# Edge pairs of a graph network fetched to SBUF once, ahead of the two edge passes

## The edit

All pairs go to one tile `pairs_all` in SBUF, ahead of the passes: 105 turns' worth and then 140 turns' worth issued by SP during the sort, and the last 158 turns' worth by ACT during the first product, four transfers of 128 pairs to a turn as before. One DVE instruction computes all of `lane_all` after the first product. In both passes ACT copies a turn's four index columns from `pairs_all` to the index ring, and POOL's gather waits for that copy. SP issues only the four attribute loads. In ACT's program the lags of the other steps rise, so that the copy stands four turns ahead of them.

```diff
+PAIR_TURNS = (0, 105, 245, Q)
...
-        src_all = sbuf("src_all", [P, T], I32, mid)
-        lane_all = sbuf("lane_all", [P, T], F32, mid)
+        pairs_all = sbuf("pairs_all", [P, T, 2], I32, mid)
...
+        def fetch_pairs(eng, engine, k):
+
+            with eng.Fori(PAIR_TURNS[k], PAIR_TURNS[k + 1]) as q:
+                for j, row in enumerate(rows_of(q, engine)):
+                    eng.dma_start(pairs_all[:, dyn(q * G + j, 1), :], pairs_h[dyn(row, P), :]).then_inc(pairs_in[k].sem, 16)
...
                     sp.dma_start(starts_h.rearrange("(p j) c -> p (j c)", p=P),
                                  zeros[:, 0:TT * 3 // P]).then_inc(starts_zero.sem, 16)
+                    fetch_pairs(sp, SP, 0)
                     sp.wait_ge(ends_out.sem, 1)
...
                     sp.dma_start(part_at[:, :], part_tile[:, :].rearrange("o (p k) -> o p k", k=KC))\
                         .then_inc(part_at_in.sem, 16)
+                    fetch_pairs(sp, SP, 1)
                     at, cur = sorted_in[0]
                     sp.wait_ge(sorted_step.sem, at)
                     sp.dma_start(keys_h.rearrange("(p j) c -> p (j c)", p=P), keys[cur]).then_inc(keys_out.sem, 16)
...
+                @block.scalar
+                def _(a):
+                    fetch_pairs(a, ACTE, 2)
+
                 @block.tensor
                 def _(pe):
                     multiply_panels(pe, ring, nodes, 3 * D + 1, ps, 0, (0, 0, 1), lambda k, c, pair: None)
...
                         past(sp, rows_used, q - (GPI - 1))
-                        if first:
-                            past(sp, src_kept, q - (GPI - 1))
-                            past(sp, fields, q - (GPI - 1))
-                            for j, row in enumerate(rows_of(q)):
-                                sp.dma_start(idx_ring[:, r, j, :], pairs_h[dyn(row, P), :])\
-                                    .then_inc(idx_ready[r].sem, 16)
-                        else:
-                            sp.dma_start(idx_ring[:, r, :, 0], src_all[:, dyn(q * G, G)])\
-                                .then_inc(idx_ready[r].sem, 16)
-                        for j, row in enumerate(rows_of(q)):
+                        for j, row in enumerate(rows_of(q, SP)):
...
+                def stage(a, q, turn, r):
+
+                    past(a, rows_used, q - (GPI - 1))
+                    a.activation(idx_ring[:, r, :], pairs_all[:, dyn(q * G, G), 0], ACT.Copy).then_inc(idx_kept.sem, 1)
...
-                        g.wait_ge(idx_ready[r].sem, base[idx_ready[r]] + (turn + 1) * (16 * (G if first else 1)))
+                        past(g, idx_kept, q + 1)
...
-                        if first:
-                            v.wait_ge(idx_ready[r].sem, base[idx_ready[r]] + (turn + 1) * (16 * G))
-                            cs = dyn(q * G, G)
-                            v.tensor_tensor(lane_all[:, cs], idx_ring[:, r, :, 1], tile_node[:, cs],
-                                            ALU.subtract).then_inc(fields.sem, 1)
-                            past(v, fields, q + 1)
...
-                            past(a, gate1, q - 2)
...
-                        turns(a, [(tanh, 3), (gelu, 2), (keep, 0)])
+                        turns(a, [(tanh, 5), (gelu, 4), (lambda q, t, r: stage(a, q, t, r), 0)])
...
-                        turns(a, [(lambda q, t, r: keep_attrT(a, q, t, r, KB, edge_mm), 0), (relu, 1)])
+                        turns(a, [(lambda q, t, r: keep_attrT(a, q, t, r, KB, edge_mm), 4), (relu, 5),
+                                  (lambda q, t, r: stage(a, q, t, r), 0)])
...
         mean_layer()
+        lane_all = sbuf("lane_all", [P, T], F32, mid)
...
+                for k in range(3):
+                    v.wait_ge(pairs_in[k].sem, 16 * G * (PAIR_TURNS[k + 1] - PAIR_TURNS[k]))
+                v.tensor_tensor(lane_all[:, :], pairs_all[:, :, 1], tile_node[:, :], ALU.subtract).then_inc(vec.sem, 1)
```

More of the change, by code:

```diff
@@ L257, in graph_kernel @@
         scatter_go = sem("scatter_go")
-        idx_ready = [sem(f"idx_ready{k}") for k in range(GPI)]
+        pairs_in = [sem(f"pairs_in{k}") for k in range(3)]
+        idx_kept = sem("idx_kept")
         attr_ready = [sem(f"attr_ready{k}") for k in range(GPI)]
@@ L265, in graph_kernel @@
         gathered = [sem(f"gathered{k}") for k in range(GPI)]
-        src_kept = sem("src_kept")
-        fields = sem("fields")
         hot = sem("hot")
@@ L323, in dyn, with rows_of @@
             return bass.ds(start, n)
+        def rows_of(q, engine):
+            return nc.values_load_multi_w_load_instructions(
+                tile_row[0:1, dyn(q * G, G)], [engine], min_val=0, max_val=PADDED,
+                skip_runtime_bounds_check_because="clamped to the last tile's row")[1]
+        def fetch_pairs(eng, engine, k):
+            with eng.Fori(PAIR_TURNS[k], PAIR_TURNS[k + 1]) as q:
+                for j, row in enumerate(rows_of(q, engine)):
+                    eng.dma_start(pairs_all[:, dyn(q * G + j, 1), :], pairs_h[dyn(row, P), :]).then_inc(pairs_in[k].sem, 16)
         sort_ctx = ExitStack()
@@ L695, in graph_kernel @@
                 sign = stmp("sign", [P, 8])
-                before2 = src_all[0:NB, 0:NB].bitcast(F32)
-                ones2 = src_all[0:NB, NB:2 * NB].bitcast(F32)
+                before2 = stmp("before2", [NB, NB])
+                ones2 = stmp("ones2", [NB, NB])
                 ones_w = stmp("ones_w", [NB, NW])
@@ L1654, in edge_pass @@
         def edge_pass(kind, table, width):
-            first = kind == "gated"
             ctx = ExitStack()
@@ L1670, in edge_pass @@
                 attr_ring = tmp("attr_ring", [P, GPI, G, EA if kind == "gated" else KB])
-                idx_ring = tmp("idx_ring", [P, GPI, G, 2 if first else 1], I32)
+                idx_ring = tmp("idx_ring", [P, GPI, G], I32)
                 if kind == "gated":
@@ L1686, in edge_pass @@
                     msg = tmp("msg", [P, 3, G, D])
-                base = {s: s.n for s in (idx_ready + attr_ready + gathered + [gather_go, fields, src_kept, hot, summed, added,
+                base = {s: s.n for s in (attr_ready + gathered + [gather_go, idx_kept, hot, summed, added,
                                                                 attrT, attrT_kept, edge_mm, edge_used, edge_act,
@@ L1699, in _ @@
                 def _(sp):
-                    if first:
+                    if kind == "gated":
                         sp.wait_ge(copied.sem, 16 * COPIES)
[L1703 to L1706, removed]
                     def load(q, turn, r):
                         past(sp, rows_used, q - (GPI - 1))
-                        if first:
-                            past(sp, src_kept, q - (GPI - 1))
-                            past(sp, fields, q - (GPI - 1))
-                            for j, row in enumerate(rows_of(q)):
-                                sp.dma_start(idx_ring[:, r, j, :], pairs_h[dyn(row, P), :])\
-                                    .then_inc(idx_ready[r].sem, 16)
-                        else:
-                            sp.dma_start(idx_ring[:, r, :, 0], src_all[:, dyn(q * G, G)])\
-                                .then_inc(idx_ready[r].sem, 16)
-                        for j, row in enumerate(rows_of(q)):
+                        for j, row in enumerate(rows_of(q, SP)):
                             if kind == "gated":
@@ L1739, in gather @@
                     def gather(q, turn, r):
-                        g.wait_ge(idx_ready[r].sem, base[idx_ready[r]] + (turn + 1) * (16 * (G if first else 1)))
+                        past(g, idx_kept, q + 1)
                         g.sem_inc(gather_go.sem, 1)
                         for j in range(G):
-                            idx = idx_ring[:, r, j, 0:1]
+                            idx = idx_ring[:, r, j:j + 1]
                             g.indirect_dma_start(
@@ L1926, in edge_pass @@
                     uses = len(range(r, Q, GPI))
-                    idx_ready[r].n += 16 * uses * (G if first else 1)
                     attr_ready[r].n += 16 * uses * G
                     gathered[r].n += 16 * uses * G
-                for s in (gather_go, hot, summed):
+                for s in (gather_go, idx_kept, hot, summed):
                     s.n += Q
                 added.n += T
-                if first:
-                    fields.n += Q
-                    src_kept.n += Q
                 for s in (attrT_kept, edge_mm, edge_used, edge_act):
@@ L1970, in _ @@
                 chain(v, vec, v.tensor_scalar(half_gb2[:, :], gb2[:, :], 0.5, None, ALU.mult))
+                for k in range(3):
+                    v.wait_ge(pairs_in[k].sem, 16 * G * (PAIR_TURNS[k + 1] - PAIR_TURNS[k]))
+                v.tensor_tensor(lane_all[:, :], pairs_all[:, :, 1], tile_node[:, :], ALU.subtract).then_inc(vec.sem, 1)
+                vec.n += 1
                 v.wait_ge(act.sem, 1)
```

## What the kernel has to compute

```python
def mean_layer(x, src, dst, W, b):                      # layer 0
    return segment_sum(x[src] @ W + b, dst) / clip(degree, 1)

def gated_layer(x, src, dst, edge_attr_32, ...):        # layer 1
    edge_input = concatenate([x[src], edge_attr_32], -1)
    messages = gelu(edge_input @ mW1 + mb1) @ mW2 + mb2
    gates = sigmoid(gelu(edge_input @ gW1 + gb1) @ gW2 + gb2)
    aggregated = segment_sum(messages * gates, dst)
    ...                                                 # node update, layernorm

def filter_layer(x, src, dst, edge_attr_17, ...):       # layer 2
    h = relu(edge_attr_17 @ W1.T + b1)
    agg = segment_sum((h @ W2.T + b2) * x[src], dst)
    return relu(x @ Ws.T + bs + agg @ Wn.T + bn)

# layer 3: three graph convolutions.  Each layer: x = x + layer(relu(layernorm(x)))
```

## Baseline

| what | value |
|---|---|
| median of 3 runs | 9560.7 us (9544.59 to 9572.21) |
| profiled execution: time, span | 9547.78 us, 9546.0 us |
| PE busy | 6156.4 us (64%) |
| DVE busy | 4842.9 us (51%) |
| POOL busy | 3221.4 us (34%) |
| ACT busy | 1776.4 us (19%) |
| mean granted clock of PE | 0.696 |

### One profiled run, no edit

The page is one execution under the profiler, slowest core; times in us unless marked ns, Lnnn a source line. Parts: engine busy times, 40 slices in busy tenths (PEclk is TensorE's granted clock), DMA queues, the critical chain, the costliest instruction groups (busy, mean ns, idle before and its releaser), DMA issues. The chain is left out here.

```text
span 9546.0 us, 148104 instructions
## 1 busy us (share of the span) xinstructions
PE 6156.4 (64%) x29799; PEld 4255.9 (45%) x29800; DVE 4842.9 (51%) x20045; ACT 1776.4 (19%) x3492; POOL 3221.4 (34%) x3353
## 2 busy tenths in 40 slices
PE   1512666678545455445455548888878788879999
PEld 0511333356333333333333325555555555568777
DVE  6887999942455555555555543333333333332222
ACT  0002666610211111111111111111111111100000
POOL 0003000000455545545445425555555555500000
PEclk9975555579766666776666666666566666669999
DMA  1051222245322222222222312222222222226666
GB/s 35 1 183 39 75 75 75 75 166 203 73 61 61 61 60 62 61 61 62 60 61 62 61 24 34 35 34 35 34 35 36 35 34 35 34 96 260 240 242 235
DMA packets 1052830, 765.90 MB, mean 80 GB/s; under 512 B 869013, under 2 KB 978277, under 8 KB 1033206
## 3 DMA queue, kind: packets, MB, share of 16 engines
q1 hardware_dynamic: 897158, 511.13, 18.6%
q0 software_dynamic: 131808, 243.11, 10.9%
q10 hardware_dynamic: 23776, 10.58, 0.4%
HBM read 659.36 MB, written 143.22 MB: 84 GB/s over the span
## 5 line engine op out<-in xcount | busy, mean ns | idle before, releaser
L1745 POOL DMA_INDIRECT rows<-node_rows_wide,idx_ring x1612 | 1536.4, 953 | 1524.8 <-DMA idx_ring<-sorted_pairs 1054.7
L1745 POOL DMA_INDIRECT rows<-node_rows,idx_ring x1612 | 1525.4, 946 | 1193.9 <-DMA idx_ring<-src_all 704.0
L1794 PE MATMUL ps_sum<-hots,act_ring 128*97 128x128 f32 x3224 | 702.6, 387 | 1514.0 <-DVE accT L1788 931.7
L1794 PEld LDWEIGHTS ps_sum<-hots,act_ring 128*97 128x97 f32 x3224 | 579.5, 243 | 1863.4 <-DVE accT L1788 1653.0
L1782 DVE TENSOR_SCALAR hots<-iota,lane_all 128x128 f32<-128x128 f32 x1612 | 462.3, 288 | 1797.1 <-remote 1250.1
L1794 PE MATMUL ps_sum<-hots,msg 128*96 128x128 f32 x3224 | 717.1, 396 | 434.2 <-DVE hots L1782 246.1
L1321 PE MATMUL ps_conv<-conv_rows,adj_ring 128*128 128x288 bf16 x7497 | 943.1, 288 | 47.7 <-DMA adj_ring<-adjacency 26.0
L1821 PE MATMUL ps_e<-w1e,aT 128*128 128x384 f32 x1612 | 922.3, 716 | 26.0 <-DVE aT L1856 26.0
L1099 PE MATMUL ps_blocks<-dst_hot,src_hot 128*128 128x256 bf16 x2792 | 659.6, 417 | 411.0 <-ACT ps_blocks L1120 287.4
L1788 DVE TENSOR_TENSOR accT<-accT,ps_sum 97x128 f32 (+1 forms) x3224 | 905.8, 281 | 11.3 <-DVE accT L1788 5.2
L1321 PEld LDWEIGHTS ps_conv<-conv_rows,adj_ring 128*128 128x128 f16 x7497 | 738.7, 99 | 236.8 <-issue 26.8
(11 more groups left out here) (323 smaller groups left out, 6537.7 us busy)
## 6 DMA issues: line engine op xcount, KB each, us to landing
adj_ring<-adjacency SPq DMA_DIRECT2D x144, 2176.0 KB, 7.8
adjacency<-panels SPq DMA_DIRECT2D x588, 128.0 KB, 1.7
idx_ring<-sorted_pairs SPq DMA_DIRECT2D x1612, 1.0 KB
attr_ring<-sorted_attr SPq DMA_DIRECT2D x1612, 16.0 KB
rows<-node_rows_wide,idx_ring POOLq DMA_INDIRECT x1612
attr_ring<-sorted_attr SPq DMA_DIRECT2D x1612, 8.5 KB
rows<-node_rows,idx_ring POOLq DMA_INDIRECT x1612
sorted_attr<-in_edge_attr SPq DMA_DIRECT2D x5, 5000.0 KB
```

Of the source, the lines that this page charges most:

```text
L1745: g.indirect_dma_start(out=rows[:, r, j, 0:width], out_offset=None, in_=table, in_offset=bass.IndirectOffsetOnAxis(ap=idx, axis=0)).then_i ...
L1794: last = pe.matmul(ps_sum[0:M, r % 2, j, :], what(r, j), hots[:, r % 2, j, :], start=True, stop=True)
```

## Expected

The prediction took SP's issuing to bound the gated pass, with the filter turn 82% PE-busy: 9561 less 825 (gated) less 255 (filter) plus 70 (exposed fetches) gives 8550 us, between 8180 and 9000.

## Timing with the edit

Slower: a run takes 1.4% more time than it did.

The changed kernel takes 9681.92 us (median of 6 runs, 9674.5 to 9692.7); the kernel before took 9546.37 us (median of 6 runs, 9539.13 to 9572.21). The ratio is 1.0137, 95% interval 1.0124 to 1.0151: slower by 1.4%.

The account below looks back on a forecast made before the run.

Parts of the forecast that it names:

- the fetches would mostly hide: Ahead of the passes: 1612 pair fetches, about 1015 us of issue under sort and first product, only 70 us showing.
- way to the other side: Ahead of the passes: fetches queue behind attribute copies, all 1015 us show, filter gains nothing, 9750 us; chance of slower 0.05.
- SP's issuing sets the gated turn: Gated pass: SP's eight issues set the 7.65 us turn; without index loads 5.6 us, saving 825 us.
- The two equations: Both passes: four index plus four attribute issues cost 7.65 us, one plus four about 5.75; hence 0.63 and 1.3 each.
- the filter turn would fall to 6.1 us: Filter pass: turn, 82% PE-busy, goes from 6.73 to about 6.1 us without index loads, saving 255 us.

## Looking back

### Why the prediction was wrong

**The outcome.** The prediction was 8550 us, faster; measured was 9682 us, slower by 1.4%. The main cause is the way in which the pairs are fetched: 1612 transfers of 1 KB, of which 381 us stand exposed ahead of the passes. With as many bytes fetched by two large transfers (each tile then holds pairs of other edges) the kernel took 9331 us, 351 us less and 2.5% faster than the kernel before. Against the terms of the forecast's sum, the fetches show 381 us and not 70, the gated pass gained 374 us and not 825, and the filter pass lost 163 us where it was to gain 255.

**The step that the fetches would mostly hide (70 us to show) failed first.** Their price was too low, and the place of their end was not checked. They were priced at 0.63 us an issue, 1015 us in all. In the trace 420 took 327.55 us, 560 took 500.46 us and ACT's 632 went from 2227.0 to 2732.9 us, 1334 us together. A turn's four took 2.91 us on SP and 2.99 us on ACT in the median, 0.73 and 0.75 us each. The second batch took longer because its first eight issues alone lasted 97 us, from 535.2 to 632.3 us: they went out while the large attribute copies, issued by SP at 503 to 511 us, kept the DMA engines full until 632 us. The longest single issue took 22 us (first line: ns min/median/max; second line: busy us of each engine from 560 to 600 us, then granted clock, DMA share and GB/s):

```profile
L336 SPq DMA_DIRECT2D pairs_all<-sorted_pairs x980: 206/342/22054, 173.0 to 1035.3; - x196
```

```profile
560.00:600.00 40.00, 7.35 (x32) 6.55 (x32) 30.80 (x27) 4.79 (x8) 0.00 (x0) 0.51 1.00 335
```

SP's second batch began only at 535 us, and in the kernel before the sorted keys were stored at 834 us: room for 300 us, not for 500. ACT's batch of 506 us began near the start of a product whose last matmul came 323 us later. Both overhangs, 202 and 180 us, are on the path that sets the end, because the next thing in that engine's program is what all others wait for. The mechanism stood in the prediction as its way to the other side (fetches that queue behind the attribute copies and hold the keys' store and the product's end); it was put at 70 us in the likeliest case, without comparing each batch with the time there was for it.

The Trainium skill, DMA: Bandwidth & Descriptors, section "Issuing engines are not separate DMA queues", says that issuing from several engines saves only the sequencer's time to initiate a transfer, which it calls usually small beside the transfer itself. Here SP's time for a transfer of 1 KB was 0.73 us, with 1.7 us from issue to landing. The landings overlapped and one engine's issues didn't, so that issuing came to 1334 us in all: for many small transfers the second half of that sentence doesn't hold. The same page, section "Rules for kernel authors", advises to coalesce many small transfers into one; the run with two large ones, whose issues took 4.5 us in place of the 1334 us, agrees.

**The step that SP's issuing sets the gated turn, and that four attribute issues at 1.3 us each would leave 5.6 us, failed in its second half.** SP was the limit before: it waited for other engines only 11 us between 3000 and 5000 us, and with its index loads gone the turn fell from 7.60 to 6.67 us. But the gain was 374 us and not 825 us, since the next limit is not SP. With three of four attribute loads left out the turn was still 6.46 us. With three of four gathers left out it was 3.93 us, so all the rest of the turn fits in 3.93 us (at a granted clock of 0.96 in place of 0.74), and the gathers are what holds it at 6.67 us. POOL needs 5.0 us for four; the 1.7 us above that are idle time of POOL, 5 us after every run of 12 gathers. What makes these 1.7 us stays open: with the gathers paced to one turn at a time the SP instructions of 0.6 us or more went from 947 of 4544 to 81 of 4156, but the turn rose to 7.34 us. ACT's order changed in the gated pass too, with its other two steps four and five turns behind the index copy in place of two and three, and no run put that back. The two equations behind 0.63 and 1.3 us took the slow stretches of SP for the price of its issues: undisturbed, SP issues an attribute load every 0.5 us.

What happens in such a run of gathers stands in the timeline of the changed kernel (start, us, engine, line, and in brackets the idle time before):

```profile
4011.04 1.11 PE L1797 MATMUL ps_sum<-hots,act_ring 128*97 128x128 f32 x8 [1.59 <-DVE accT L1791]
...
4013.84 0.19 ACT L1736 ACTIVATE idx_ring<-pairs_all 128x4 int32 x1
...
4018.15 0.35 DVE L1782 TENSOR_SCALAR hots<-iota,lane_all,gate 128x128 f32<-128x128 f32 x1 [4.80 <-remote]
...
4019.99 2.02 PE L1797 MATMUL ps_sum<-hots,act_ring 128*97 128x128 f32 x8 [6.55 <-issue]
...
4023.73 0.30 ACT L1842 ACTIVATE th<-z,half_gb 128x4 f32<-128x4 f32 x1 [9.70 <-DVE z L1871]
...
4025.55 0.19 ACT L1736 ACTIVATE idx_ring<-pairs_all 128x4 int32 x1
...
4026.53 1.05 POOL L1754 DMA_INDIRECT rows<-node_rows_wide,idx_ring  x1 [5.02 <-ACT idx_ring L1736]
```

By the matmuls' modelled ends PE's sums are done at 4012.2 us, but DVE, which waits for their signal, starts at 4018.15 us; the signal itself is recorded at 4018.01 us. POOL gathers without a break from 4006.7 to 4021.5 us meanwhile. DVE and PE go on near the end of that run, ACT after it, and ACT's next index copy, which POOL waits for, comes at 4025.55 us.

**The step that the filter turn would fall to 6.1 us failed.** It rose from 6.76 to 7.16 us, 163 us in all. The prediction looked at the transfer that goes and not at the order that comes: in ACT's program the index copy waits for the product of six turns ago and stands between ACT's other two steps of consecutive turns. With the order of before put back, the copy last, the filter stretch fell by 230 us to 2651 us and the kernel to 9455 us. So without the new order the change is worth 66 us to the filter pass, not 255 us, and the order cost 230 us. Part of that goes with PE's granted clock, which was 0.62 before, 0.60 in the changed kernel and 0.68 with the order put back.

### What to carry to other kernels

When work is moved under another stage, price it by the work of one whole step of the new loop (here 0.73 us for each 1 KB transfer, back to back, and more where large copies stand before it), and hold each batch against the time from where it can start to the next instruction of that engine that others need; the part that is longer is exposed in full. When a copy is given to an engine that works in program order, ask what its wait holds back behind it. And when the limiting engine is relieved, look for the next one by leaving out its work in a run, one engine at a time: here, with only a quarter of the attribute loads left, the gated turn was 0.2 us shorter, and with only a quarter of the gathers left 2.7 us.

### What the hardware showed that was not expected

While POOL issues indirect gathers back to back in the gated pass, many of SP's instructions begin to crawl some 4 us into the run. SP's register operations, each 37 ns in the median, take about 0.7 us when they are slow, and so do its moves and the issues of its transfers. The lines of SP's attribute loads between 3000 and 5000 us in the changed kernel (ns min/median/max), and in the gated stretch with three of four gathers left out:

```profile
L1730 SPq FUSED_REGOPS  x1198: 3/37/1407, 3000.4 to 4994.9; - x200
```

```profile
L1730 SPq FUSED_REGOPS  x1396: 37/37/37, 3002.1 to 4379.6; - x200
```

Counted in the trace of the changed kernel between 3000 and 5000 us, by the time since the run of gathers began, the share of SP's instructions that took 0.6 us or more:

```
us into the run   0-2   2-4   4-6   6-8   8-10  10-12  12-14  14-16
share slow        0.00  0.06  0.32  0.67  0.47  0.76   0.78   0.82
```

The kernel before has it too, with runs of eight gathers in place of twelve: 560 slow instructions of 7387 between 3000 and 5000 us (waits on semaphores left out). With gathers paced to four at a time it was 81 of 4156 in the gated pass, though still 393 of 4140 between 6000 and 7900 us in the filter pass. With runs of twelve but only a quarter of SP's attribute loads it was 168 of 1907, so the gathers are not the only condition. The DMA engines' mean busy share in the stretch is 0.28, so on average they are far from full; what the instructions wait for is not shown by these runs.
